# Fewer warm-up products ahead of the transposes, two more around them, and one load of x on another queue

## The chip, the cores and the metric

One Trainium2 chip, all 8 cores. Each core computes the outputs of 512 tokens; the cores don't talk to each other. The metric is the device time of the slowest core, in microseconds (us), as the median of several executions.

## The reference

One layer with attention and a mixture of experts beside it, on x of 4 batches x 1024 tokens x 128 features, all in float32:

```python
xn = _layernorm(x, axis=-1)
x = x + _L0_attn_ref(xn, Wq, Wkv_down, Wk_up, Wv_up, Wo) + _L0_ffn_ref(xn, router_w, router_b, w1, w2)
...
q = (x @ Wq.T).reshape(b, t, N_HEADS, HEAD_DIM)
kv_latent = x @ Wkv_down.T
k = (kv_latent @ Wk_up.T).reshape(b, t, N_HEADS, HEAD_DIM)
v = (kv_latent @ Wv_up.T).reshape(b, t, N_HEADS, HEAD_DIM)
attn = jax.nn.softmax(jnp.einsum('bqhd,bkhd->bhqk', q, k) * scale, axis=-1)
...
logits = x @ router_w + router_b
h = jax.nn.gelu(jnp.einsum('btd,edf->ebtf', x, w1), approximate=False)
y = jnp.einsum('ebtf,efd->ebtd', h, w2)
out = jnp.einsum('bte,ebtd->btd', gates[..., :E], y) + gates[..., E:] * x
```

There are 8 heads of 32 features, 8 experts of 512 hidden features (all are computed, the gates of the top two of nine logits weight them) and a latent of 64 features for keys and values.

## The kernel before

A core takes 512 own tokens (half a batch) for the queries and the experts, and all 1024 tokens of its batch for keys and values. So it loads x in three pieces, one tile being 128 tokens: tiles 0 and 1 (L236, on SP's queue), tiles 2 and 3 (L336, on ScalarE's queue), and the "other half", tiles 4 to 7 (L239, on SP's queue, the fourth transfer there, behind the router's weights, L237, and the query weights, L238). Behind it on SP follow the key and value weights `kvw` (L240, L241) and the experts' weights (L242 onwards).

The start of the program, about 12 us long, goes so. VectorE computes mean and variance of each tile (L481, L484), ScalarE makes the inverse deviation out of it by a logarithm and an exponential (L342, L344), and both normalise: VectorE tiles 0, 1, 2, 4, 5 (L489), ScalarE tiles 3, 6, 7 (L369). TensorE turns each tile (`turn_x`, L672: pieces 0 and 1 are two own tiles each, piece 2 the four of the other half), ScalarE copies the turned piece to `xf` (L349). TensorE's order is written out by hand: warm-up products, `turn_x(0)`, `turn_x(1)`, the router's four small products (L684), the two query products (L738), `turn_x(2)`, a transpose of the key and value weights (L813), the first expert's first product (L700), the latents (L745) and so on. Each instruction waits on semaphores for its inputs.

The warm-up products multiply a tile of ones by itself, 128 x 128 by 128 columns, in float32; their results are never read. In the trace each of them stands as two matmul records; a 128-column transpose is one record, and a 512-column product of float32 two.

After the start TensorE works through 36 steps of experts, interleaved with score products for the row maxima, and then through attention; each core's program is the same.

Of the kernel before, what the change touches and what calls it, by code (L numbers as in the profile page):

```python
# [5 lines left out]
B, T, D = 4, 1024, 128  # L6
# [3 lines left out]
W = B * T // CORES  # L10
TT = T // 128
OT = W // 128
# [4 lines left out]
S = E * FC  # L17
EPS = 1e-5
SCALE = HD ** -0.5
WARM_UPS = 11  # L20
PB = 8

ACT_NORMS = (3, 6)
# [12 lines left out]
UP = (0, 1)  # L36
# [57 lines left out]
def count(u):  # L94

    return READ.index(u) + 1


def build(nc, x_d, xT_d, w_d, kvw_d, const_d, out_d):
    gates_d = nc.dram_tensor("gates_d", (E1 * OT, 128), fp32, kind="Internal").ap()  # L100
    ctx = ExitStack()
    with ctx:
        def sb(name, shape, dt=fp32, at=ctx):
            return at.enter_context(nc.sbuf_tensor(name, shape, dt))

        def sem(name):
            return ctx.enter_context(nc.semaphore(name))

        ident = sb("ident", [128, 128])
        ones = sb("ones", [128, 128])  # L110
# [23 lines left out]
        with ExitStack() as part:  # L134
# [9 lines left out]
            x = sb("x", [128, TT, D], at=part)  # L144
# [22 lines left out]
        psum = ctx.enter_context(nc.psum_tensor("psum", [128, 8, W], fp32))  # L167

        x_in = [sem(f"x_in{i}") for i in range(3)]
# [61 lines left out]
        @block.sync  # L231
        def _(sp):
            def load_expert(e):
                sp.dma_start(w_f[:, e, :], w_d[e]).then_inc(w_in[e], 16)

            sp.dma_start(x[:, 0:2, :], own[0]).then_inc(x_in[0], 16)  # L236
            sp.dma_start(const[:, QW + WOW:CONST], const_d[:, QW + WOW:CONST]).then_inc(router_in, 16)  # L237
            sp.dma_start(const[:, 0:QW], const_d[:, 0:QW]).then_inc(wq_in, 16)  # L238
            sp.dma_start(x[:, OT:TT, :], x_d[W:T].rearrange("(p t) d -> p t d", p=128)).then_inc(x_in[2], 16)  # L239
            sp.dma_start(kvw[0:R], kvw_d).then_inc(kvw_in, 16)  # L240
            sp.dma_start(kvw[R:2 * R, D + 128:D + 2 * H * HD], kvw_d[:, D + 128:D + 2 * H * HD]).then_inc(kvw_in, 16)  # L241
            sp.dma_start(w_f[:, 0, 0:F], w_d[0][:, 0:F]).then_inc(w_in[0], 16)  # L242
            sp.dma_start(w_f[:, 0, F:2 * F], w_d[0][:, F:2 * F]).then_inc(w2_first, 16)
            load_expert(1)

            sp.wait_ge(up_done, 2)
            load_expert(2)
            sp.wait_ge(ones_set, 1)
            sp.dma_start(kst[3 * HD:3 * HD + 1, :, :, :].rearrange("p g h t -> p (g h t)").bitcast(fp32),
                         ones[0:G * HG * T // 128, :]).then_inc(ones_in, 16)  # L250
            sp.dma_start(acc[:, :], xT_d).then_inc(res_in, 16)
            def stack(dst, high_low, g, rows):
                for h in range(HG):
                    for row, r in enumerate(rows):
                        sp.dma_start(dst[HD * row:HD * (row + 1), g, h, :].bitcast(fp32),
                                     high_low[r][HD * h:HD * (h + 1), g, :].bitcast(fp32)).then_inc(stacked[g], 16)

            sp.wait_ge(gatesT_set, 1)
            sp.dma_start(gates_d, gatesT).then_inc(gates_out, 16)
            sp.wait_ge(gates_out, 16)  # L260
            rows = gates_d.rearrange("(e t) p -> e (t p)", t=OT)
            for i, (a, b) in enumerate(GBC):
                sp.dma_start(gbc[:, a:b, :],
                             rows[a:b].rearrange("e n -> (e n)").partition_broadcast(128)).then_inc(gbc_in[i], 16)
                if i < 2:
                    load_expert(3 + i)
            sp.wait_ge(aux_read, count(("k", 1)))
            for g in range(G):
                for i, (dst, high_low, rows) in enumerate(((qst, (q_hi, q_lo), (0, 0, 1)), (kst, (k_hi, k_lo), (0, 1, 0)))):
                    e = 5 + 2 * g + i  # L270
                    if e < E:
                        sp.wait_ge(up_done, FC * (e - 3) + 1)
                        load_expert(e)
                    stack(dst, high_low, g, rows)
            sp.dma_start(const[:, QW:QW + WOW], const_d[:, QW:QW + WOW]).then_inc(wo_in, 16)
            for g in range(G):
                sp.wait_ge(maxT_set, g + 1)
                sp.dma_start(qst[3 * HD:3 * HD + 1, g, :, :].rearrange("p h w -> p (h w)").bitcast(fp32),
                             maxT[:, g, :].bitcast(fp32)).then_inc(max_in[g], 16)
            sp.wait_ge(res_set, 1)  # L280
            sp.dma_start(out_d[:, HALF[0]], acc[:, HALF[0]]).then_inc(out_done, 16)
            sp.wait_ge(out_done, 32)
# [51 lines left out]
        @block.scalar  # L334
        def _(act):
            act.dma_start(x[:, 2:OT, :], own[1]).then_inc(x_in[1], 16)  # L336
            nc.scalar.preload_act_table_set("natural_log_exp_and_others")

            def inverse_deviations(i):
# [41 lines left out]
            def unit(kind, g=0, *_):  # L381

                if kind == "q":
                    act.wait_ge(q_ready, 1)
                    nc.scalar.copy(q_hi[:, :, :], psum[:, AUX:AUX + 2, :]).then_inc(unit_hi_set, 1)
                elif kind == "k":
                    act.wait_ge(k_ready, g + 1)
                    nc.scalar.copy(k_hi[:, :, W * g:W * g + W],
                                   psum[:, K_BANKS[g]:K_BANKS[g] + 2, :]).then_inc(unit_hi_set, 1)
                elif kind == "v":  # L390
                    act.wait_ge(v_ready, 1)
                    nc.scalar.copy(v[:, 0:4, :].rearrange("p (b t) d -> p b (t d)", b=2),
                                   psum[:, AUX:AUX + 2, :]).then_inc(v_read, 1)
# [262 lines left out]
        def _(pe):  # L656
            pe.wait_ge(ones_set, 1)

            def turn_x(piece):
                pe.wait_ge(ident_set, 1)  # L660
                cols, bank, at = X_PIECES[piece]
                first = cols.start // 128
                for j in range((cols.stop - cols.start) // 128):
                    t = first + j
                    half = t // OT
                    before = OT - ACT_NORMS[0] if half else 0
                    if t >= ACT_NORMS[half]:
                        pe.wait_ge(xn_act, before + t - ACT_NORMS[half] + 1)
                    else:
                        pe.wait_ge(xn_set, t + 1 - before)  # L670
                    to = slice(j, W // 2, 2) if t < OT else slice(128 * j, 128 * j + 128)
                    last = nc.tensor.transpose(psum[:, bank, to], x[:, t, :], ident[:, :])  # L672
                last.then_inc(x_turned, 1)

            for _ in range(WARM_UPS):
                nc.tensor.matmul(psum[:, UP[0], 0:128], ones[:, :], ones[:, :], start=True, stop=True)
            turn_x(0)
            turn_x(1)

            def router():  # L680
                pe.wait_ge(router_in, 16)
                for t in range(OT):
                    pe.wait_ge(xf_set, t // 2 + 1)
                    last = nc.tensor.matmul(psum[:, LOGITS_BANK, RWP * t:RWP * t + E1], xf[:, 128 * t:128 * t + 128],  # L684
                                            const[:, QW + WOW:QW + WOW + E1], start=True, stop=True)
                last.then_inc(logits_set, 1)
# [244 lines left out]
```

## Time and profile before

| | us |
|---|---|
| median of 3 runs | 120.05 |
| the runs | 119.31 to 120.11 |
| the profiled execution's own time | 119.38 |
| its span, slowest core (core 1) | 117.5 |
| spans of all cores | 116.4 to 117.5 |
| TensorE (PE) busy, core 1 | 112.2 (95%) |
| VectorE (DVE) busy | 88.8 (76%) |
| ScalarE (ACT) busy | 81.4 (69%) |
| GpSimd (POOL) busy | 56.0 (48%) |

The profile comes from one execution; a span goes from the first to the last instruction of a core, and the execution's own time has 1.9 us more around it. Engines carry the names PE (TensorE's matmuls), PEld (its weight loads), DVE, ACT, POOL and SP; a q behind the name means an issued transfer. L684 is line 684 of the kernel. All times of a timeline count from the span's start. A matmul record's length holds its way through the array too, so records of a row overlap; the pace is the distance from one start to the next.

### The profile page before, as it was taken

The numbers are of one execution on the slowest core, as the hardware profiler recorded it, in microseconds if no ns is written. First come the engines' busy times: TensorE is split into PE (matmuls) and PEld (weight loads), VectorE is DVE, ScalarE is ACT, GpSimd is POOL, SyncE is SP. The second block draws the span as 40 slices with busy tenths as digits, with TensorE's granted clock in tenths as the row PEclk, the third lists the DMA queues.
The fourth block names the chain that finished last, engine by engine and source line by source line (L and its number), as shares of the span: only waits on it lengthen the run. The fifth ranks groups of instructions, "written<-read, shape, count | busy, mean of one in ns | idle before, by whom it ended". The sixth has DMA issues, their size and how long they took to land.

```text
span 117.5 us, 1610 instructions; the slowest of 8 cores (116.4 to 117.5 us)
## 1 busy us (share of the span) xinstructions
PE 112.2 (95%) x555; PEld 61.0 (52%) x555; DVE 88.8 (76%) x100; ACT 81.4 (69%) x128; POOL 56.0 (48%) x52
## 2 busy tenths in 40 slices
PE   6998999999999999999999999989999999999990
PEld 6863334554675757666566565653343433243350
DVE  0646886247977987888878788837999999989941
ACT  4337997593764847648466576379989989899440
POOL 2000042429599899999999999992000000000000
PEclk9999999999999999999999999999999999999999
DMA  3796045059999899963798000000000000000002
GB/s 78 119 218 257 0 138 150 35 166 276 323 416 283 244 250 227 269 173 89 168 218 200 29 0 3 0 0 11 0 0 0 0 0 0 6 0 0 0 0 89
DMA packets 5832, 13.03 MB, mean 111 GB/s; under 512 B 1340, under 2 KB 2304, under 8 KB 5824
## 3 DMA queue, kind: packets, MB, share of 16 engines
q1 hardware_dynamic: 5536, 12.66, 39.2%
q10 hardware_dynamic: 288, 0.26, 0.6%
q8 instruction: 4, 0.07, 0.3%
q14 instruction: 4, 0.03, 0.1%
HBM read 7.87 MB, written 0.28 MB: 69 GB/s over the span
## 4 chain that ended last, share of the span: by engine, by line
PE 84%; DMA 5%; DVE 5%; ACT 3%; SPq 1%; issue 1%
PE psum L804 15%; PE psum L841 13%; PE psum L215 11%; PE psum L217 9%; PE psum L216 9%; PE psum L726 8%; PE psum L782 6%; DMA x<-x_dram 5%; PE psum L700 3%; PE psum L855 2%; DVE halfmax L566 2%; PE psum L864 2%; PE psum L767 2%; PE psum L756 2%; PE psum L745 1%; DVE k_lo L493 1%
## 5 line engine op out<-in xcount | busy, mean ns | idle before, releaser
L566 DVE TENSOR_REDUCE halfmax<-psum 128x4 f32<-128x2048 f32 x16 | 36.7, 2293 | 9.8 <-PE psum L782 9.7
L454 ACT ACTIVATE P<-psum 128x1024 f32<-128x1024 f32 x32 | 30.7, 1029 | 4.0 <-PE psum L804 3.7
L294 POOL TENSOR_TENSOR w_lo<-w_f,w_hi 128x512 fp32r<-128x512 f32 (+1 forms) x14 | 16.7, 1208 | 23.1 <-ACT w_hi L355 19.8
L294 POOL TENSOR_TENSOR h_lo<-hf,h_hi 128x512 fp32r<-128x512 f32 x21 | 26.4, 1293 | 0.0
L635 DVE TENSOR_TENSOR sums<-sums,P 128x2048 f32<-128x2048 f32 (+1 forms) x12 | 25.3, 2114 | 1.3 <-ACT P L454 0.3
L403 ACT ACTIVATE hf<-psum 128x512 f32<-128x512 f32 x32 | 19.2, 601 | 6.1 <-PE psum L217 5.4
L402 ACT ACTIVATE h_hi<-psum 128x512 fp32r<-128x512 f32 x21 | 12.6, 602 | 11.9 <-PE psum L217 11.9
L804 PE MATMUL psum<-qst,kst 97*128 97x512 f32 x64 | 19.5, 424 | 0.2 <-ACT P L454 0.2
L804 PEld LDWEIGHTS psum<-qst,kst 97*128 97x128 f32 x64 | 10.8, 188 | 13.4 <-ACT P L454 9.8
L841 PE MATMUL psum<-P,v 128*32 128x512 f32 x128 | 16.8, 603 | 0.0
L215 PE MATMUL psum<-xhi,w_lo 128*128 128x512 f32 x28 | 14.4, 514 | 0.0
L726 PE MATMUL psum<-hf,w_f 128*128 128x512 f32 x22 | 11.5, 606 | 0.0
L217 PE MATMUL psum<-xlo,w_hi 128*128 128x512 f32 x28 | 11.1, 396 | 0.0
L216 PE MATMUL psum<-xhi,w_hi 128*128 128x512 f32 x28 | 11.0, 393 | 0.0
L310 POOL TENSOR_TENSOR acc<-acc,yg 128x512 f32<-128x512 f32 x8 | 10.4, 1296 | 0.4
L215 PE MATMUL psum<-h_hi,w_lo 128*128 128x512 f32 x21 | 9.1, 432 | 0.0
L216 PE MATMUL psum<-h_hi,w_hi 128*128 128x512 f32 x21 | 8.3, 393 | 0.0
L217 PE MATMUL psum<-h_lo,w_hi 128*128 128x512 f32 x21 | 8.2, 393 | 0.0
L782 PE MATMUL psum<-k_hi,q_hi 32*128 32x512 f32 x64 | 8.1, 495 | 0.1
L215 PEld LDWEIGHTS psum<-xhi,w_lo 128*128 128x128 f32 x28 | 5.3, 188 | 4.8 <-issue 3.5
L782 PEld LDWEIGHTS psum<-k_hi,q_hi 32*128 32x128 f32 x64 | 3.1, 181 | 6.9 <-DVE halfmax L566 4.0
L589 DVE TENSOR_TENSOR yg<-psum,gbc 128x512 f32<-128x512 f32 x8 | 5.5, 684 | 1.2 <-POOL acc L310 1.1
(95 smaller groups left out, 120.5 us busy)
## 6 DMA issues: line engine op xcount, KB each, us to landing
w_f<-w_dram SPq DMA_DIRECT2D x7, 512.0 KB, 7.1
kst<-k_hi SPq DMA_DIRECT2D x16, 128.0 KB, 2.7
gbc<-gates_d SPq DMA_DIRECT2D x2, 768.0 KB, 11.8
qst<-q_hi SPq DMA_DIRECT2D x16, 64.0 KB, 3.4
kst<-k_lo SPq DMA_DIRECT2D x8, 128.0 KB, 2.7
w_f<-w_dram SPq DMA_DIRECT2D x2, 256.0 KB, 6.3
gbc<-gates_d SPq DMA_DIRECT2D x1, 512.0 KB, 9.6
qst<-q_lo SPq DMA_DIRECT2D x8, 64.0 KB, 3.2
```

What stands on the lines that cost most here:

```text
L215: nc.tensor.matmul(out, w_lo, m_hi, start=start, stop=False)
L216: nc.tensor.matmul(out, w_hi, m_hi, start=False, stop=False)
L217: return nc.tensor.matmul(out, w_hi, m_lo, start=False, stop=stop)
L294: return nc.gpsimd.tensor_tensor(out, whole, high.bitcast(fp32), ALU.subtract)
L403: nc.scalar.activation(hf[:, e % 2, c, :], src, ACT.Gelu).then_inc(gelu_done, 1)
L454: nc.scalar.activation(P[i % PB][:, 2 * pair:2 * pair + 2, :], psum[:, bank:bank + 2, :], ACT.Exp, scale=SCALE).then_inc(drained, 1)
L566: nc.vector.reduce_max(halfmax[:, g, kh, :, qt], psum[:, AUX:AUX + HG, :], AX.X).then_inc(aux_read, 1)
L635: nc.vector.tensor_tensor(sums[:, g, :, cols], before[:, :, cols], P[i % PB][:, :, cols], ALU.add).then_inc(dve_sums, 1)
L726: last = nc.tensor.matmul(out, w_f[:, e, F + 128 * c:F + 128 * c + 128], hf[:, e % 2, c, :], start=c == 0, stop=c == FC - 1)
L782: last = nc.tensor.matmul(psum[:, AUX + h, :], q_hi[rows, g, 128 * qt:128 * qt + 128], k_hi[rows, g, W * kh:W * kh + W], start=True, stop= ...
L804: last = nc.tensor.matmul(psum[:, RING[turn % 3] + j, :], kst[:, g, 2 * pair + j, 128 * c:128 * c + 128], qst[:, g, 2 * pair + j, :], star ...
L841: last = nc.tensor.matmul(psum[rows, PS_O[g], :], v[:, c, 128 * g + HD * h:128 * g + HD * h + HD], P[i % PB][:, h, :], start=c == 0, stop= ...
```

## The change

The eleven warm-up products at the head of TensorE's program become nine; one stands between `turn_x(0)` and `turn_x(1)`, and one behind `turn_x(1)`, ahead of the router. The load of the other half of x leaves SP's queue, and is issued by ScalarE behind its load of tiles 2 and 3 and ahead of its first table load.

```diff
-WARM_UPS = 11
+WARM_UPS = (9, 1, 1)
...
             sp.dma_start(const[:, 0:QW], const_d[:, 0:QW]).then_inc(wq_in, 16)
-            sp.dma_start(x[:, OT:TT, :], x_d[W:T].rearrange("(p t) d -> p t d", p=128)).then_inc(x_in[2], 16)
             sp.dma_start(kvw[0:R], kvw_d).then_inc(kvw_in, 16)
...
             act.dma_start(x[:, 2:OT, :], own[1]).then_inc(x_in[1], 16)
+            act.dma_start(x[:, OT:TT, :], x_d[W:T].rearrange("(p t) d -> p t d", p=128)).then_inc(x_in[2], 16)
             nc.scalar.preload_act_table_set("natural_log_exp_and_others")
...
-            for _ in range(WARM_UPS):
-                nc.tensor.matmul(psum[:, UP[0], 0:128], ones[:, :], ones[:, :], start=True, stop=True)
+            def warm_up(n):
+
+                for _ in range(n):
+                    nc.tensor.matmul(psum[:, UP[0], 0:128], ones[:, :], ones[:, :], start=True, stop=True)
+
+            warm_up(WARM_UPS[0])
             turn_x(0)
+            warm_up(WARM_UPS[1])
             turn_x(1)
+            warm_up(WARM_UPS[2])
```

TensorE's program begins like this before (`psum<-ones` are the warm-ups, `psum<-ident,x` the transposes of x, `psum<-const,xf 128x9` the router, `psum<-xf,const` the queries, `psum<-ident,yg` the key and value weights' transpose, `psum<-xf,w_f` the first expert):

```order
L676 MATMUL psum<-ones 128x128 x11
L672 MATMUL psum<-ident,x 128x128 x4
L684 MATMUL psum<-const,xf 128x9 x4
L738 MATMUL psum<-xf,const 128x512 x2
L672 MATMUL psum<-ident,x 128x128 x4
L813 MATMUL psum<-ident,yg 128x64
L700 MATMUL psum<-xf,w_f 128x512
```

and like this after the change, where the lines behind the warm-ups carry numbers that are 6 higher:

```order
L678 MATMUL psum<-ones 128x128 x9
L672 MATMUL psum<-ident,x 128x128 x2
L678 MATMUL psum<-ones 128x128
L672 MATMUL psum<-ident,x 128x128 x2
L678 MATMUL psum<-ones 128x128
L690 MATMUL psum<-const,xf 128x9 x4
L744 MATMUL psum<-xf,const 128x512 x2
L672 MATMUL psum<-ident,x 128x128 x4
L819 MATMUL psum<-ident,yg 128x64
L706 MATMUL psum<-xf,w_f 128x512
```

Two products went from the head to places between and behind the own transposes; the rest stands as it did.

ScalarE's program, from its start (`x<-x_dram` are the loads of x, `rstd` the inverse deviations):

```order
-L336 DMA x<-x_dram 128x256
+L335 DMA x<-x_dram 128x256
+L336 DMA x<-x_dram 128x512
 L337 ACT_TABLE_LOAD
 L342 ACTIVATE rstd<-mv,eps 128x2
```

One transfer more is issued ahead of the table load. SP's program, from its second transfer (`const` holds router and query weights, `yg` at this time `kvw`, `w_f` the experts' weights):

```order
 L237 DMA const<-consts_dram 128x18
 L238 DMA const<-consts_dram 128x256
-L239 DMA x<-x_dram 128x512
-L240 DMA yg<-kvw_dram 64x640
-L241 DMA yg<-kvw_dram 64x384
+L239 DMA yg<-kvw_dram 64x640
+L240 DMA yg<-kvw_dram 64x384
+L241 DMA w_f<-w_dram 128x512
```

The key and value weights and all that follows stand one place further ahead there.

## Rows read from the trace of the kernel before

**Rows 1.** Spans by core: us from first to last instruction, mean granted TensorE clock.
```profile
...
core 1: 117.5 us, clock 1.000
...
core 4: 116.4 us, clock 0.999
core 5: 117.4 us, clock 0.997
```

**Rows 2.** Chain that ended last, core 1, first 25 us: start us, us, what.
```profile
...
2.11 5.77 DMA x<-x_dram
```

**Rows 3.** Timeline, core 1, TensorE: start us, us, what [idle before <-releaser].
```profile
...
1.05 4.59 PE L676 MATMUL psum<-ones 128*128 128x128 f32 x22 [1.05 <-DVE ones L473]
5.79 0.49 PE L672 MATMUL psum<-ident,x 128*128 128x128 f32 x2
6.45 0.51 PE L672 MATMUL psum<-ident,x 128*128 128x128 f32 x2 [0.16 <-DVE x L489]
6.98 1.06 PE L684 MATMUL psum<-const,xf 128*128 128x9 f32 x8
7.89 1.96 PE L738 MATMUL psum<-xf,const 128*128 128x512 f32 x4
10.35 0.90 PE L672 MATMUL psum<-ident,x 128*128 128x128 f32 x4 [0.50 <-DVE x L489]
...
11.38 1.12 PE L700 MATMUL psum<-xf,w_f 128*128 128x512 f32 x2
```

**Rows 4.** Timeline, core 4: ScalarE, VectorE, TensorE.
```profile
...
1.06 5.06 PE L676 MATMUL psum<-ones 128*128 128x128 f32 x22 [1.06 <-DVE ones L473]
...
3.79 0.30 ACT L342 ACTIVATE rstd<-mv,eps 128x2 f32<-128x2 f32 x1 [1.32 <-DVE mv L484]
...
4.36 0.60 DVE L489 TENSOR_SCALAR x<-x,mv,rstd 128x128 f32<-128x128 f32 x2
...
5.91 1.06 PE L672 MATMUL psum<-ident,x 128*128 128x128 f32 x4
...
7.10 1.03 PE L684 MATMUL psum<-const,xf 128*128 128x9 f32 x8
...
7.98 1.96 PE L738 MATMUL psum<-xf,const 128*128 128x512 f32 x4
...
10.52 1.13 PE L700 MATMUL psum<-xf,w_f 128*128 128x512 f32 x2
```

**Rows 5.** Timeline, core 1, VectorE: statistics of the other half.
```profile
...
7.90 0.87 DVE L481 BATCH_NORM_STATS2 stats<-x 128x6 f32<-128x128 f32 x4 [1.60 <-DMA x<-x_dram]
```

**Rows 6.** Timeline, core 5: VectorE and TensorE.
```profile
...
7.82 0.87 DVE L481 BATCH_NORM_STATS2 stats<-x 128x6 f32<-128x128 f32 x4 [1.89 <-DMA x<-x_dram]
...
11.30 0.30 PEld L700 LDWEIGHTS psum<-xf,w_f 128*128 128x128 f32 x2
```

**Rows 7.** Timeline, core 1: transfers issued, and ScalarE's table load.
```profile
...
0.75 0.41 ACTq L336 DMA_DIRECT2D x<-x_dram  x1
...
1.19 1.28 ACT L337 ACT_TABLE_LOAD   x1 [1.19 <-PEq L924]
...
2.11 0.43 SPq L239 DMA_DIRECT2D x<-x_dram  x1
```

**Rows 8.** Line L238 (query weights), core 1: issue, and time to landing.
```profile
...
L238 SPq DMA_DIRECT2D const<-consts_dram x1: 429/429/429, 1.6 to 1.6; - x1
...
DMA to landing us min/median/max: 4.7/4.7/4.7
```

**Rows 9.** Line L242 (first expert's w1), core 2: issue, and time to landing.
```profile
...
L242 SPq DMA_DIRECT2D w_f<-w_dram x1: 586/586/586, 3.8 to 3.8; - x1
...
DMA to landing us min/median/max: 6.6/6.6/6.6
```

**Rows 10.** Busy time by stretch, core 1: us, then busy us (x records).
```profile
...
24.00:60.00 36.00, 35.90 (x160) 21.91 (x158) 28.58 (x18) 22.90 (x45) 32.37 (x28) 1.00 0.85 241
```

**Rows 11.** Line L676 (warm-ups), core 4: duration ns min/median/max, first and last start.
```profile
...
L676 PE MATMUL psum<-ones x22: 421/421/582, 1.1 to 5.7; 128*128 128x128 f32 x22
```

## The prediction

> **What bounds the kernel now.** I read first the spans of the cores [rows 1], because the metric is the slowest of eight: cores 1 and 5 (117.5 and 117.4 us) stand a full microsecond behind core 4 (116.4). The chain that ended last, on core 1, names where that starts: it hangs for 5.77 us, from 2.11 to 7.88, on the load of the other half of x [rows 2]; VectorE's statistics of it follow at 7.90 [rows 5]. Then I read TensorE's timeline on core 1 [rows 3]. My milestone is the start of the first expert product (L700), after which nothing of the change acts: 11.38 us. From there to the end of the span it is 106.1 us on core 1 (117.5 - 11.38), 106.1 on core 5 (117.4 - 11.30) and 105.9 on core 4 (116.4 - 10.52) [rows 1, 3, 4, 6]. What the start loses therefore arrives at the end undiminished; between 24 and 60 us TensorE is busy for 35.90 of 36 us [rows 10], and nothing there gives time back.
>
> Two ways lead to the milestone, and the later one decides. **The x way:** from the statistics to L700 it is 3.48 us on core 1 (7.90 to 11.38) and 3.48 on core 5 (7.82 to 11.30) [rows 3, 5, 6]: statistics, two small ScalarE steps, four normalisations, four transposes with waits between them. **The TensorE way:** from the start of the query products (L738) to L700 it is 2.54 us on core 4 (7.98 to 10.52), where x had long been ready and the four transposes ran without a wait [rows 4]. On core 1 it would have given 7.89 + 2.54 = 10.43; x made it 11.38. So x costs the slowest core 0.95 us, and TensorE stands idle 0.50 us at 10.35 for it [rows 3].
>
> **The moved load.** On SP it is the fourth transfer and is issued at 2.11; on ScalarE's queue it comes second, behind one that is issued at 0.75 for 0.41 us, so at about 1.19, where the table load stands now: 0.92 us earlier [rows 7]. On SP the kvw loads and everything behind them are issued one slot (0.47 us) earlier. ScalarE's table load, 1.28 us long, moves from 1.19 to about 1.6 and ends at 2.9; the first function begins at 3.79 on core 4, whose tokens come first, so I cost it at nothing; that cover is 0.9 us [rows 4, 7]. What the transfer gains in landing is not shown by any row, for before had only 128 KB on ScalarE's queue. Bounds: below nothing, if kvw and weights now share the engines with it, by 0.3 us for that half transfer more (my estimate); above, 1.5 us, if it lands where the query weights ahead of it landed: they were issued at 1.64 and took 4.7 us, to 6.3, against 7.88 [rows 2, 8]. I take 0.9, the issue time, which also lies between. VectorE could use all of it: it had waited 1.60 us at 7.90 [rows 5]. The x way on core 1 then gives 7.90 - 0.9 + 3.48 = 10.48.
>
> **The warm-up products.** A product is two records. At the low clock a record takes 0.21 us (core 4: 22 in 5.06 us less the 0.42 that the last one's length adds, none shorter than 421 ns), at the high one 0.11 (eight router records in 1.06 us, the last 0.26 long) [rows 3, 4, 11]. On core 4 the low clock (1.2 GHz by this pace) lasts until behind the own transposes, which end about 6.97, and the router at 7.10 runs at 2.4 GHz; on core 1 the clock rises within the warm-ups, whose 22 records take 4.59 us there against 5.06 [rows 3, 4]. (The mean granted clock of 0.999 on core 4 [rows 1] can't hold this start, so I go by the pace of the records.) Eleven products at the low clock run from 1.05 to 5.9 and hold back the transposes: 5.91 on core 4, though VectorE had its first tile ready at 4.7 [rows 4]. Nine end at 4.89, 0.85 us earlier (4 x 0.21). The one between the transposes costs 0.22 at the high clock: core 1 has a hole there from 6.02 to 6.45 while it waits for VectorE, so it is free; at the low clock it is 0.43. The one behind them falls into the wait for ScalarE's copy (6.74 to 6.98 on core 1) [rows 3]: free at the high clock, up to 0.43 at the low one.
> Core 4 at the low clock: transposes from 4.89, then 0.43 four times, to 6.6; router 6.7, the clock up at about 7; query products at 7.6, milestone 10.15, against 10.52. Core 1 at the high clock: 10.43, as before. Core 1's tokens with core 4's clock: 5.79 + 4 x 0.43 = 7.5, router 0.9, 8.4, milestone 10.94.
>
> **The sum.** The clock's rise differs from core to core, so on the slowest of eight the milestone lies between 10.48 (x way) and 10.94 (late tokens and late clock together); I take 10.8, nearer the upper end, because the slowest counts. Another floor is the first expert's weights: issued about 3.8, 6.6 us to landing on core 2, 10.4 [rows 9]; it does not bind. 11.38 - 10.8 = 0.6 us gained. The profiled execution took 119.38, so 118.8 of its own; the median shown is 120.05, so 119.5.
>
> **Rivals.**
> *The clock rises late (slower).* On the cores shown TensorE was busy without a pause from 1.05 until its clock rose. Now core 1 would stand idle from 4.89 to 5.79, still at the low clock if its rise had not come by then. If the rise is put off by that pause into the middle of router and query products, then on core 1: 7.5, router at the low clock 8 x 0.21 = 1.7, then the 2.54 of the TensorE way and 0.43 more for each of two of the four query records that still run at the low clock (0.85 in place of 0.43 us): 12.6; a core with tokens 0.3 us earlier 12.3. That is 0.9 to 1.2 us behind 11.38: 121.0 or 121.2. It decides wherever pause and low clock meet. For it: core 4 shows that a core can be at the low clock until 7 us, and on the slower tokens such a core has the pause. Against it: the pause is under a microsecond, and the one of 0.50 us before 10.35 left the clock up: the first expert product's two records behind it take 1.12 us, as on core 4 [rows 3, 4]. The Trainium skill (TensorE: Matmul & The Clock Gate, Part 1) says that the default is the throttled clock and that activity releases it; by this rule the pause speaks against the change.
> *Nothing gained by the queue.* If the 16 engines are what x waits for, it lands at 7.88 as before, and the x way leaves 11.38: 120.05. For it: the kvw loads take its place on SP and run beside it. The Trainium skill (DMA: Bandwidth & Descriptors, Issuing engines are not separate DMA queues) says that transfers of all queues run on the same engines and only issue time is saved. Against it: its 5.77 us are long for 256 KB, and it no longer stands behind the query weights.
> *The query weights become late.* They now share with x. If the two change places, they land at 7.9 instead of 6.3, just when core 1 begins its query products (7.89) [rows 3, 8]; with 0.3 us more of contention the milestone is 8.2 + 2.54 = 10.74, still not behind 10.8. A core at the low clock until then pays nothing. So 119.5 to 119.8.
>
> **Chances.** Forecast 0.48; late clock 0.32; no gain 0.12; weights late 0.08. The likeliest one's own range: from 10.43 at the milestone to no more than 11.1, that is 0.95 to 0.3 gained, 119.1 to 119.8. The whole range takes in the late clock at its upper price, 121.2, and on the other side a median whose x landed later than in this profile (the executions shown spread over 0.8 us): 118.8. Over 1% (1.2 us, about what a measurement of this kernel can tell from no change) is no less than the highest price above; only landings later than the profiled one make it faster by so much (0.15), only a late clock on the latest core slower (0.13); 0.72 within.
>
> **What would show it.** Right: VectorE's wait before the statistics of the other half ends at about 7.0 or earlier on cores 1 and 5; the nine products end by 4.9; L706 (the old L700) starts at 10.4 to 10.9 on all cores, with 106 us behind it. Late clock: a core whose router or query records keep 0.21 or 0.85 us spacing, and L706 behind 12. Nothing gained: statistics at 7.9 still. The prediction is wrong in its base if the 106 us behind the milestone change.

## The result, and the profile after

The changed kernel takes 121.07 us (median of 5 runs, 120.62 to 122.31), the kernel before on the same chip 119.62 (119.31 to 120.11): a ratio of 1.0117, 95% interval 1.0083 to 1.0151. It is slower by 1.2%, where 119.5 us were predicted. A ratio given here leaves out runs that lie more than 1.5% above the fastest of the same kernel (of the changed kernel's repetition below it keeps five of 12), while medians and counts leave out only the runs of 132 us and more, in which two or more cores ran at a mean granted clock near 0.83.

The profiled execution took 120.66 us. Its spans and mean granted clocks show two cores apart from the rest:

```profile
...
core 0: 118.9 us, clock 0.980
core 1: 116.6 us, clock 1.000
core 2: 117.4 us, clock 0.994
core 3: 117.0 us, clock 0.993
core 4: 118.7 us, clock 0.986
core 5: 116.7 us, clock 0.994
```

Core 1, the slowest before [rows 1], is now among the fastest, 0.9 us shorter. Cores 0 and 4 are 1.3 us and more behind all others, and they alone have a mean clock below 0.99. The other four runs say the same: in each, one or two cores stand at 118.8 to 120.5 us with a mean clock of 0.972 to 0.986, the others at 117.7 at most.

TensorE's timeline on core 0, the slowest (start us, us, what), answers to the one shown of before [rows 3]:

```profile
...
1.05 4.08 PE L678 MATMUL psum<-ones 128*128 128x128 f32 x18 [1.05 <-DVE ones L473]
6.12 0.49 PE L672 MATMUL psum<-ident,x 128*128 128x128 f32 x2 [0.99 <-DVE x L489]
6.45 0.39 PE L678 MATMUL psum<-ones 128*128 128x128 f32 x2
6.78 0.51 PE L672 MATMUL psum<-ident,x 128*128 128x128 f32 x2
7.12 0.39 PE L678 MATMUL psum<-ones 128*128 128x128 f32 x2
7.34 1.01 PE L690 MATMUL psum<-const,xf 128*128 128x9 f32 x8
8.21 3.66 PE L744 MATMUL psum<-xf,const 128*128 128x512 f32 x4
11.71 0.60 PE L672 MATMUL psum<-ident,x 128*128 128x128 f32 x4
...
12.44 1.12 PE L706 MATMUL psum<-xf,w_f 128*128 128x512 f32 x2
```

and this is the granted clock (the last number but two) in four stretches of the same core:

```profile
...
4.00:8.00 4.00, 3.01 (x21) 2.62 (x20) 3.52 (x20) 2.26 (x8) 0.00 (x0) 1.00 0.78 186
8.00:8.50 0.50, 0.50 (x5) 0.50 (x5) 0.07 (x1) 0.37 (x2) 0.00 (x0) 0.77 0.74 258
8.50:11.50 3.00, 3.00 (x4) 1.06 (x4) 2.43 (x13) 1.11 (x3) 0.00 (x0) 0.50 0.50 201
11.50:12.50 1.00, 1.00 (x7) 0.56 (x5) 0.83 (x5) 0.15 (x1) 0.00 (x0) 0.91 0.00 0
```

The clock had risen shortly before the end of the nine warm-ups: their 18 records take 4.08 us, where six cores need 4.11 or 4.21 and 4.21 is the low clock throughout. (The 1.00 of the first stretch can't show this; the column reads 1.00 ahead of a first rise too.) Then TensorE stood idle for 0.99 us, to 6.12, and waited for VectorE's normalising. It ran the transposes, the two added products and the router at the high clock, and then, from 8.3 to 11.7 us, the chip granted half of it. The query products (L744, L738 before) take 3.66 us where they took 1.96 [rows 3]. L706 starts at 12.44; on core 4, with the same course, at 12.06. The six other cores start it at 10.11 to 10.47. Of the eight, those two had paused for 0.99 and 0.83 us behind the warm-ups, the six others for 0.59 at most. This is core 1:

```profile
...
5.49 0.49 PE L672 MATMUL psum<-ident,x 128*128 128x128 f32 x2 [0.33 <-DVE x L489]
...
7.58 1.96 PE L744 MATMUL psum<-xf,const 128*128 128x512 f32 x4
9.38 0.60 PE L672 MATMUL psum<-ident,x 128*128 128x128 f32 x4
...
10.11 1.12 PE L706 MATMUL psum<-xf,w_f 128*128 128x512 f32 x2
```

The load of the other half of x did what it was moved for, and more. VectorE's statistics of it (the first of these rows is core 1's, the second core 5's) begin at 6.01 and 5.93, where they began at 7.90 and 7.82 [rows 5, 6], and nothing is waited for. Those were the two latest cores before; on the mean of all eight the load lands 1.5 us earlier (issued at 1.2 and landed 4.5 us later, in place of 2.1 and 5.1). The rows after the change:

```profile
...
6.01 0.87 DVE L481 BATCH_NORM_STATS2 stats<-x 128x6 f32<-128x128 f32 x4
```

```profile
...
5.93 0.86 DVE L481 BATCH_NORM_STATS2 stats<-x 128x6 f32<-128x128 f32 x4
```

Yet from L706 to the end of the span it is now 106.5 us on core 1 (116.6 - 10.11) where it had been 106.1, 106.4 on core 0 (118.87 - 12.44), and 106.9 on core 3 (117.0 - 10.14). The way from L706 to the issue of the last write did not grow: 103.8 us on core 1 (113.9 - 10.11) against 103.9 (115.3 - 11.38). What grew is that last transfer. Here are the issue of the second write of the output, and the times from issue to landing of both writes (the smallest and the largest number are the two), core 1, before and then after:

```profile
...
L461 ACTq DMA_DIRECT2D outT<-acc x1: 350/350/350, 115.3 to 115.3; - x1
...
DMA to landing us min/median/max: 1.7/1.7/1.8
```

```profile
...
L461 ACTq DMA_DIRECT2D outT<-acc x1: 344/344/344, 113.9 to 113.9; - x1
...
DMA to landing us min/median/max: 1.7/2.0/2.4
```

The first write, on SP's queue, takes 1.7 us in both. The other, on ScalarE's, took 1.8 us before (2.0 on core 3) and takes 2.4 now, from 2.3 to 2.8 over the eight cores.

### The profile page after: what moved, and what is told of

It reads as the page before. It is cut to its first block, busy times and chain, and to the rows that moved or that the text cites. A ratio compares the mean times of both kernels' runs of the same rounds, so it can differ in the third digit from the quotient of the medians.

```text
span 118.9 us, 1610 instructions; the slowest of 8 cores (116.6 to 118.9 us)
## 1 busy us (share of the span) xinstructions
PE 112.8 (95%) x555; PEld 61.5 (52%) x555; DVE 88.8 (75%) x100; ACT 81.2 (68%) x128; POOL 55.6 (47%) x52
## 4 chain that ended last, share of the span: by engine, by line
PE 87%; DVE 5%; DMA 3%; ACT 2%; issue 0%
PE psum L810 15%; PE psum L847 13%; PE psum L215 11%; PE psum L217 9%; PE psum L216 9%; PE psum L732 8%; PE psum L788 6%; PE psum L744 3%; DMA x<-x_dram 3%; PE psum L706 3%; PE psum L861 2%; DVE halfmax L566 2%; PE psum L870 2%; PE psum L773 2%; PE psum L762 2%; PE psum L751 1%
## 5 line engine op out<-in xcount | busy, mean ns | idle before, releaser
L402 ACT ACTIVATE h_hi<-psum 128x512 fp32r<-128x512 f32 x21 | 12.6, 601 | 12.0 <-PE psum L217 11.9
L810 PEld LDWEIGHTS psum<-qst,kst 97*128 97x128 f32 x64 | 10.8, 188 | 13.4 <-ACT P L454 9.8
L309 POOL TENSOR_TENSOR acc<-acc,yg 128x512 f32<-128x512 f32 x8 | 10.4, 1299 | 0.4
## 6 DMA issues: line engine op xcount, KB each, us to landing
gbc<-gates_d SPq DMA_DIRECT2D x2, 768.0 KB, 11.7
```

Of the source, the lines that this page charges most:

```text
L810: last = nc.tensor.matmul(psum[:, RING[turn % 3] + j, :], kst[:, g, 2 * pair + j, 128 * c:128 * c + 128], qst[:, g, 2 * pair + j, :], star ...
```

## The experiments

At this point theory P was: what is lost is lost to the pause behind the warm-ups, after which a clock that has risen can fall back. Its rival Q: the moved load is what opens the pause, by making the own tokens later. And T, on the end: ScalarE's queue is slower at the end because of the moved load. Every kernel here is timed against the kernel before on its own chip: 119.75, 119.64 and 119.63 us (medians of the three rounds of kernels), never above 120.4 in the 84 runs that count. A core "lost its clock" where its mean granted clock is 0.986 or less, or where its span is 119 us or more because the clock rose late.

| kernel | warm-ups | other half of x | median us (runs) | runs above 120.4 | ratio, 95% interval |
|---|---|---|---|---|---|
| changed kernel, again | 9, 1, 1 | ACT, second | 121.88 (12) | 8 | 1.0005, 0.997 to 1.004 |
| a_load_only | 11, 0, 0 | ACT, second | 119.96 (9) | 4 | 0.9993, 0.9954 to 1.0031 |
| b_warm_only | 9, 1, 1 | SP | 119.85 (12) | 2 | 0.9999, 0.998 to 1.0019 |
| c_11_1_1 | 11, 1, 1 | ACT, second | 119.42 (12) | 0 | 0.9974, 0.9956 to 0.9993 |
| d_7_1_1 | 7, 1, 1 | ACT, second | 122.27 (6) | 6 | 1.0223, 1.0191 to 1.0255 |
| e_out_on_sp | 11, 1, 1 | ACT, second | 119.49 (12) | 0 | 0.999, 0.9974 to 1.0006 |
| f_router_on_act | 11, 0, 0 | SP | 119.83 (12) | 5 | 1.0028, 1.0001 to 1.0054 |
| g_load_behind_table | 9, 1, 1 | ACT, behind the table | 119.15 (9) | 3 | 0.9948, 0.9929 to 0.9967 |
| h_11_1_1_behind_table | 11, 1, 1 | ACT, behind the table | 119.30 (12) | 0 | 0.9982, 0.9961 to 1.0003 |
| i_two_on_act | 11, 1, 1 | ACT, first | 119.06 (11) | 0 | 0.9942, 0.9916 to 0.9969 |
| j_11_1_1_sp | 11, 1, 1 | SP | 119.61 (12) | 0 | 0.9996, 0.9975 to 1.0016 |
| k_own_later | 11, 1, 1 | ACT, second | 124.92 (5) | 5 | 1.0446, 1.0388 to 1.0504 |

### The two parts of the change apart

The load alone:

```diff
-WARM_UPS = (9, 1, 1)
+WARM_UPS = (11, 0, 0)
```

> Eleven warm-up products at the head as before, none between or behind; only the load of the other half of x is moved to ScalarE's queue. Theory P (the loss is the pause that two products fewer leave behind the warm-ups; a clock that had risen falls back about three microseconds later): the clock keeps up on all or nearly all cores, x is no longer waited for, L706's place starts at 10.2 to 10.9 on every core; 118.8 to 119.3, faster than before by 0.4 to 0.8 us. Theory Q (the moved load runs beside the own tokens and makes them later, and this is what opens the pause): own tokens land later by 0.2 us or more on the mean, some core still pauses and falls to the low clock, 120.3 or more.

Neither theory came out clean. Five of nine runs are at 118.9 to 120.0, about the gain that was predicted, and four at 120.5 to 122.7, with a core that lost its clock. In the profiled one core 4 did, behind a pause of 1.05 us that eleven products left too, since its own tokens were late; TensorE's rows:

```profile
...
1.05 4.29 PE L678 MATMUL psum<-ones 128*128 128x128 f32 x22 [1.05 <-DVE ones L473]
6.40 0.49 PE L672 MATMUL psum<-ident,x 128*128 128x128 f32 x2 [1.05 <-DVE x L489]
...
7.59 1.66 PE L690 MATMUL psum<-const,xf 128*128 128x9 f32 x8
9.10 3.76 PE L744 MATMUL psum<-xf,const 128*128 128x512 f32 x4
```

Core 1 of the same execution lost it too, behind a pause of only 0.25 us and a hole of 0.17 between its transposes, about what core 5 of the kernel before has (0.19 and 0.17) with no loss:

```profile
...
5.85 0.49 PE L672 MATMUL psum<-ident,x 128*128 128x128 f32 x2 [0.25 <-DVE x L489]
...
7.95 3.41 PE L744 MATMUL psum<-xf,const 128*128 128x512 f32 x4
```

A long pause is therefore not the only way to the loss.

The warm-ups alone:

```diff
             sp.dma_start(const[:, 0:QW], const_d[:, 0:QW]).then_inc(wq_in, 16)
+            sp.dma_start(x[:, OT:TT, :], x_d[W:T].rearrange("(p t) d -> p t d", p=128)).then_inc(x_in[2], 16)
...
             act.dma_start(x[:, 2:OT, :], own[1]).then_inc(x_in[1], 16)
-            act.dma_start(x[:, OT:TT, :], x_d[W:T].rearrange("(p t) d -> p t d", p=128)).then_inc(x_in[2], 16)
```

> Nine, one and one warm-up products as after the change, but the other half of x stays on SP's queue. Theory P: the pause is there without the moved load; one core or more falls back to 1.2 GHz behind it, L706's place there behind 12.0; 120.5 to 121.3, no better than the whole change. Theory Q: without the moved load the own tokens come in time and the clock stays up: 119.3 to 120.0, as before.

The median is 0.1 us above before, as Q has it. But the clock was lost here too: two runs at 121.6 and 121.7, and in four more one core at 118.0 to 118.2 with a mean clock of 0.983 to 0.986. The kernel before has such cores as well (8 of its 28 runs beside these, at 117.9 to 118.3 us). So a lost clock is no news of the change, but it got more frequent: one core or more lost it in 20 of 84 runs of the kernel before, in 4 of 9 with the load alone, in 6 of 12 with the warm-ups alone and in 13 of 17 with both. And it got dearer. With x on SP's queue a clock that falls back costs 0.5 to 0.9 us on the slowest core, since there x is waited for about one microsecond anyway; with x early and the slow last write such a core stands at 118.7 and more. The runs are too few to give each half of the change its share. A pause of one length does not always lose the clock either. Core 4 of this kernel had one of 0.86 us, and its query products ran in 1.96 us:

```profile
...
1.05 3.69 PE L678 MATMUL psum<-ones 128*128 128x128 f32 x18 [1.05 <-DVE ones L473]
5.60 0.49 PE L672 MATMUL psum<-ident,x 128*128 128x128 f32 x2 [0.86 <-DVE x L489]
...
7.70 1.96 PE L744 MATMUL psum<-xf,const 128*128 128x512 f32 x4
```

### The number at the head

Eleven at the head and the two added ones, load moved:

```diff
-WARM_UPS = (9, 1, 1)
+WARM_UPS = (11, 1, 1)
```

> Eleven warm-up products at the head, one between the transposes, one behind, load moved. Theory P: the pause is as short as before the change, the two added products hide in waits where the clock is high and cost up to 0.9 us where it is low: 119.0 to 119.8. If instead the products between and behind are what costs, it is slower than the eleven alone by 0.4 us or more.

No core of the 12 runs lost its clock (96 cores, none under 0.99), and the runs lie within 118.88 and 119.67. It is 0.3% faster than before, interval 0.1 to 0.4%. The two added products did no harm: against the load alone they took away the losses. They fill the hole between the own transposes and the one ahead of the router. Seven at the head:

```diff
-WARM_UPS = (9, 1, 1)
+WARM_UPS = (7, 1, 1)
```

> Seven warm-up products at the head, so a pause of 1.5 us or more behind them, load moved. Theory P: more cores fall back or rise late than with nine: 121.0 to 122.5. Theory Q (the number at the head does not matter): the same as with nine, 121.0 within 0.3 us, or faster, since the transposes are held back by nothing.

As P has it: all six runs at 121.7 to 122.8. In the profiled one a single core keeps its clock (116.4 us); two fall back after a rise, and on the five others router and query products run at the low clock (1.71 or 1.72 us and 3.57 to 3.76 us), with L706 at 13.07 to 13.71.

The changed kernel was run once more beside other kernels:

> The changed kernel once more, beside the others on their chip. If the first measurement holds: 120.5 to 121.5, with at least one core in nearly every run that has fallen to the low clock (its mean granted clock 0.97 to 0.986, its span 118.5 or more). If that was the chip's: 119.5 to 120.0 as with the warm-ups alone changed.

The first measurement holds, and is worse: eight of 12 runs at 120.6 to 122.5. The four others (118.9 to 119.9) show what the change gives where the clock holds. The profile shows the other form of the loss, on core 3: a clock that does not rise at all before about 14 us.

```profile
...
1.05 4.21 PE L678 MATMUL psum<-ones 128*128 128x128 f32 x18 [1.05 <-DVE ones L473]
6.16 0.66 PE L672 MATMUL psum<-ident,x 128*128 128x128 f32 x2 [0.89 <-DVE x L489]
...
7.88 1.72 PE L690 MATMUL psum<-const,xf 128*128 128x9 f32 x8
9.45 3.76 PE L744 MATMUL psum<-xf,const 128*128 128x512 f32 x4
13.01 1.06 PE L672 MATMUL psum<-ident,x 128*128 128x128 f32 x4
...
14.20 1.12 PE L706 MATMUL psum<-xf,w_f 128*128 128x512 f32 x2
```

The nine warm-ups run at the low clock to the end (4.21 us), the pause comes while it is still low, and router (1.72 us, where 1.0 is usual), query products and the four transposes of the other half all run at 1.2 GHz; only L706 (1.12 us) is at the high one. L706 starts at 14.20, and the span is 120.6: this form costs 1.8 us more than the fall on core 0. It is the form of the seven runs of this repetition at 121.8 to 122.5, and no kernel with eleven products at the head shows it, save k below, whose tokens are late.

The products at the head, the added ones and all loads as before:

```diff
-WARM_UPS = 11
+WARM_UPS = (11, 1, 1)
```

> Eleven, one and one warm-up products, all loads as before the change: the two added products alone. Theory P: the falls of the clock that show in 8 of 28 runs of the kernel before (one core at 118.0 to 118.3, mean clock 0.982) are gone; the runs around 120.1 with them; otherwise no change, since x is still waited for: median 119.4 to 119.7. If the added products cost by themselves: 119.9 or more.

As expected, no core lost its clock in 12 runs (the kernel before has it in 6 of 25 beside it), and the median is the same, because x is still waited for; L706 starts at 11.42 on the slowest core.

### The pause itself

Thirteen products, and the own tokens made later on purpose:

```diff
-            sp.dma_start(x[:, 0:2, :], own[0]).then_inc(x_in[0], 16)
             sp.dma_start(const[:, QW + WOW:CONST], const_d[:, QW + WOW:CONST]).then_inc(router_in, 16)
+            sp.dma_start(x[:, 0:2, :], own[0]).then_inc(x_in[0], 16)
```

> Eleven, one and one warm-up products, load moved, and on SP's queue the router's 9 KB ahead of the first own tokens, which so are issued 0.45 us later. Theory P: it is the length of the pause between warm-ups and transposes that decides, so with the same thirteen products the pause reaches that of the changed kernel (0.5 to 1.3 us), and cores lose the clock again: runs of 120.5 and more in a third or more of the executions, median 119.8 to 121.5. Rival (what decides is the number of products): no such run, median 119.9, all of it the 0.45 us.

The tokens came much later than by 0.45 us. VectorE's first statistics start at 5.32 to 7.11 on five cores of the profiled run (5.87 on core 3, the row below, and 7.11 on core 7) and at 3.90 to 4.27 on the three others; no core of any other profile has them behind 4.48. So the dose was larger than meant, and the effect is too: 124.3 to 125.8, up to six cores of a run at 0.966 to 0.971.

```profile
...
5.87 0.49 DVE L481 BATCH_NORM_STATS2 stats<-x 128x6 f32<-128x128 f32 x2 [4.86 <-DMA x<-x_dram]
```

```profile
...
1.05 4.53 PE L678 MATMUL psum<-ones 128*128 128x128 f32 x22 [1.05 <-DVE ones L473]
7.80 0.50 PE L672 MATMUL psum<-ident,x 128*128 128x128 f32 x2 [2.21 <-DVE x L489]
...
9.33 1.72 PE L690 MATMUL psum<-const,xf 128*128 128x9 f32 x8
10.90 3.76 PE L744 MATMUL psum<-xf,const 128*128 128x512 f32 x4
```

The same number of products as in c, the same load, and a pause of 2.21 us. The clock costs core 3 about 0.7 us in the router and 1.8 in the query products; the rest of its delay is the late tokens themselves. The five cores with late tokens paused for 1.32 to 2.92 us and all lost the clock, the three others for 0.38 at most and kept it. So the number of products alone does not hold the clock; a long pause behind them loses it.

All profiles of the study, 14 with eight cores each, say the same. Of the 16 cores that paused for 0.83 us or more between the warm-ups and the first transpose, 15 lost the clock, by a fall or a late rise; of the 96 with a shorter pause three did (0.25, 0.67 and 0.77 us).

### When the load is issued

Nine, one, one, and the load behind the table load:

```diff
-            act.dma_start(x[:, OT:TT, :], x_d[W:T].rearrange("(p t) d -> p t d", p=128)).then_inc(x_in[2], 16)
             nc.scalar.preload_act_table_set("natural_log_exp_and_others")
+            act.dma_start(x[:, OT:TT, :], x_d[W:T].rearrange("(p t) d -> p t d", p=128)).then_inc(x_in[2], 16)
```

> Nine, one, one warm-up products; the other half of x on ScalarE's queue, issued behind its table load at about 2.5 us and not at 1.2, so that it isn't in flight beside the first of the own tokens. Theory Q (the moved load delays the own tokens, which lengthens TensorE's pause): own tokens land by 3.9 on all cores, falls of the clock get as rare as with the warm-ups alone changed, 119.6 to 120.1. Theory P (the pause of the nine is all there is to it): as often as in the changed kernel, 120.5 to 121.5.

Six of nine runs are at 118.9 to 119.3; three are at 122.3 to 122.7, clock lost. But this kernel does not test Q, because the load was not issued later. ScalarE's queue issued it at 1.22 beside the running table load, where the changed kernel has it at 1.18 (core 3):

```profile
...
1.19 1.28 ACT L336 ACT_TABLE_LOAD   x1 [1.19 <-PEq L930]
...
1.22 0.42 ACTq L337 DMA_DIRECT2D x<-x_dram  x1
```

What moved is the table load, from 1.66 to 1.19. In its transfers the kernel is the changed one again, and three losses in nine runs, against eight in 12 on the same chip, are within what chance gives. With eleven ahead:

> Eleven, one and one warm-up products, and the other half of x on ScalarE's queue behind the table load. Theory P (fewer products ahead are what loses the clock): no core falls or rises late, no run above 119.9, median 119.2 to 119.5. If runs of 120.5 or more still come, the clock is lost for another reason than the products.

No loss, 119.15 to 119.76, as P has it; the load is issued at 1.21 here too, so this is c once more. The rest of Q, that the moved load makes the own tokens later on some cores, has signs for it and no proof. On core 0 after the change VectorE's first statistics start at 4.20, and 9 of the 64 cores of the eight profiles with the load second on ScalarE's queue and the own tokens first on SP's have them behind 3.96; none of the 32 cores of the four profiles with the load on SP's does. The means differ by less than 0.1 us (3.62 against 3.54).

### The last write

The output's second half from SP's queue:

```diff
             sp.dma_start(out_d[:, HALF[0]], acc[:, HALF[0]]).then_inc(out_done, 16)
+            sp.wait_ge(res_set, 2)
+            sp.dma_start(out_d[:, HALF[1]], acc[:, HALF[1]]).then_inc(out_done, 16)
...
-            act.wait_ge(res_set, 2)
-            act.dma_start(out_d[:, HALF[1]], acc[:, HALF[1]]).then_inc(out_done, 16)
```

> Eleven, one, one warm-up products, load moved, and the second half of the output written from SP's queue, not from ScalarE's. Theory T (the moved load makes ScalarE's queue slower for the transfer it issues at the end: 2.4 us to landing in place of 1.8): the second half lands 1.8 us after its issue, the way from L706's place to the end is 106.0 to 106.2 again in place of 106.6, 118.7 to 119.0, that is 0.5 to 0.7 us below the same kernel with the write on ScalarE's queue. If the write is slow for another reason (all eight cores ending closer together, say), it stays at 2.4 us and 119.4.

A miss: 119.49, no better than c. On SP the second write takes 1.9 to 3.2 us over the eight cores. This kernel told nothing of ScalarE's queue. The kernel before, with the router's weights moved in the place of x:

```diff
-            sp.dma_start(const[:, QW + WOW:CONST], const_d[:, QW + WOW:CONST]).then_inc(router_in, 16)
...
             act.dma_start(x[:, 2:OT, :], own[1]).then_inc(x_in[1], 16)
+            act.dma_start(const[:, QW + WOW:CONST], const_d[:, QW + WOW:CONST]).then_inc(router_in, 16)
```

> The kernel before, with the router's 9 KB moved to ScalarE's queue as its second transfer; the other half of x stays on SP's. Theory T1 (a third transfer on ScalarE's queue, of whatever size, makes its last one slow): the output's second half takes 2.4 us to landing, span 0.5 us longer than before. Theory T2 (it is the 256 KB or the x load itself): 1.8 us, as before; 119.3 to 119.9.

9 KB in place of 256 KB do the same to the last write, core 1:

```profile
...
L461 ACTq DMA_DIRECT2D outT<-acc x1: 353/353/353, 114.6 to 114.6; - x1
...
DMA to landing us min/median/max: 1.8/2.2/2.7
```

So it is a third transfer on that queue that goes with the slow write, and not the size of the one added. And the cores with a lost clock, 118.0 or so before, stand at 118.4 to 118.9 here, and in one run at 120.7: the same loss, and the slower end behind it. The counter-test keeps the load on ScalarE's queue and takes the own tokens off it:

```diff
             sp.dma_start(x[:, 0:2, :], own[0]).then_inc(x_in[0], 16)
+            sp.dma_start(x[:, 2:OT, :], own[1]).then_inc(x_in[1], 16)
...
-            act.dma_start(x[:, 2:OT, :], own[1]).then_inc(x_in[1], 16)
             act.dma_start(x[:, OT:TT, :], x_d[W:T].rearrange("(p t) d -> p t d", p=128)).then_inc(x_in[2], 16)
```

> Eleven, one and one warm-up products; both loads of own tokens on SP's queue, only the other half of x and, at the end, the output's second half on ScalarE's. Theory T1 (a third transfer on ScalarE's queue lands 0.6 us later than a second one would): the output's second half takes 1.8 us to landing, and the way from L706's place to the end is 106.0 to 106.2 us. The second own tokens are issued 0.4 us later; VectorE wants them 0.5 us behind their landing, so at most 0.1 us is lost there. 118.7 to 119.1. Rival: the 256 KB of x on the queue are what slows its last transfer: 2.4 us, 119.4.

The last write, core 1, is at its old pace:

```profile
...
L461 ACTq DMA_DIRECT2D outT<-acc x1: 350/350/350, 115.0 to 115.0; - x1
...
DMA to landing us min/median/max: 1.7/1.7/1.8
```

All profiles but that of e, whose write is on SP's queue, sort by this count: where the write is the second transfer on ScalarE's queue it takes 1.7 to 2.0 us (before, b, i and j, 32 cores), where it is the third 2.1 to 2.8 (nine profiles, 72 cores). This is the kernel with the lowest median: 118.76 to 119.42, no core lost, 0.58% below before (interval 0.31 to 0.84%). It even pays for it ahead: the other half of x now lands (4.7 on core 1) before the second part of the own tokens, for which VectorE waits 0.24 us, and TensorE pauses 0.40 us:

```profile
...
5.37 0.49 DVE L481 BATCH_NORM_STATS2 stats<-x 128x6 f32<-128x128 f32 x2 [0.24 <-DMA x<-x_dram]
```

```profile
...
1.05 5.06 PE L678 MATMUL psum<-ones 128*128 128x128 f32 x22 [1.05 <-DVE ones L473]
6.52 0.50 PE L672 MATMUL psum<-ident,x 128*128 128x128 f32 x2 [0.40 <-DVE x L489]
...
11.28 1.12 PE L706 MATMUL psum<-xf,w_f 128*128 128x512 f32 x2
```

From L706 it is 105.9 us (117.15 - 11.28).

## Why the prediction was wrong

The forecast was 119.5 us (faster by 0.6 on its sum), the result 121.07, slower by 1.2%. By its own steps:

**That the start bounds, and that its loss arrives undiminished: right.** Cores that gained or lost at L706 kept it through TensorE's work. "The 106 us behind the milestone" were wrong at one end, by a step that was not in the sum: the moved transfer is the second on ScalarE's queue and makes the output's write the third, and this lands 0.5 to 1.0 us later (f and i tie it to the count; why the count matters is open). The working counted what the load's move does to the transfers issued beside it, and not to the last one of that queue, 113 us later.

**The moved load: right in kind, small in size.** It was taken at 0.9 us and bounded by 1.5. On cores 1 and 5 the statistics start 1.9 us earlier, and the mean landing over eight cores is 1.5 us earlier. The query weights took 5.3 us in place of 4.7 on core 1 and landed at 6.9, before the query products at 7.58, so they were not late.

**The nine products, and the two others, where the clock holds: right in kind.** The records of the nine end at 4.92 to 5.26. The 4.89 of the prediction does not follow from its own numbers (0.85 less than 5.9 is 5.05). The transposes' start is then set by the tokens, and L706 starts at 10.11 to 10.47 where 10.4 to 10.9 was said and 10.8 was taken. In its good runs the kernel does take 118.9 to 119.9, around the forecast of 119.5, but by two misses that cancel: the milestone is 0.3 to 0.7 us earlier than the sum has it, and the last write lands 0.5 to 1.0 us later.

**The step that failed is the choice between forecast and rival.** "The pause is under a microsecond", and the one of 0.50 us ahead of 10.35 "left the clock up": this was the ground on which the late clock got 0.32. But a pause under a microsecond is enough. In the two profiles of the changed kernel the four cores that paused for 0.83 to 1.03 us all lost the clock, and the twelve that paused for 0.59 at most all kept it; the 0.50 was no measure for 0.9. And one such core is enough for a slow execution: 20 of 136 cores of the changed kernel lost the clock, one in seven, which put 13 of 17 executions above 120.4. As far as its text shows, the prediction took the slowest of eight into account for the milestone, but weighed the loss by what a single core would do.

**The rival's price agrees with the result, but by luck.** It gave 121.0 to 121.2; measured 121.07. It had the rise put off, with the router and two of the four query records at the low clock, and the milestone at 12.6. A late rise does occur (core 3 of the repetition), but there all four query records and the next transposes stay at the low clock, the milestone is 14.20 and the executions take 121.8 to 122.5. The result's own profile shows the other form, which no step had: a clock that had risen within the warm-ups falls back three microseconds later, behind the pause, and takes 1.7 us out of the query products. Core 0's sum: query products at 8.21, 2.54 us to L706, 1.70 for the half clock, together 12.45 (12.44 in the row); 106.4 behind it, of which the slower write is a part, make 118.9.

With seven products ahead six of six runs lost the clock, with eleven, one and one none of 59 did (c, e, h, i and j). The Trainium skill (TensorE: Matmul & The Clock Gate, Part 1) says that activity releases the throttled clock; these runs agree. The load of x was issued 0.9 us earlier and landed 1.5 us earlier on the mean. By the Trainium skill (DMA: Bandwidth & Descriptors, Issuing engines are not separate DMA queues) only the time of the issue is saved, so here the measurement decides against it; that the other half of x no longer stands behind the query weights is a likely reason, which no run isolates.

## What to carry to other kernels

Warm-up products have to reach to the moment at which the slowest core's real work can start: here a pause of 0.83 us or more behind them cost 15 of 16 cores the high clock for the products that follow, on whichever core had the latest data, and the slowest of eight sets the time. Two products more, put into waits, cost nothing measurable; nine at the head in place of eleven cost 1.4% (121.07 against 119.42) and, in the repetition, more. When a transfer is moved to another queue, look at the last transfer of that queue too; and where an execution's time has two bands, count runs beside the median.

## What was not expected of the hardware

- A 128 KB write at the end of the program that is the third transfer on ScalarE's queue takes 2.1 to 2.8 us from issue to landing, whether the transfer added ahead of it has 9 KB (2.4 to 2.7) or 256 KB; as the second it takes 1.7 to 2.0, in the kernel before and in b, i and j. Why is open. The write as the second of two at the end of SP's queue took 1.9 to 3.2 us as well.
- TensorE's clock fell back to 1.2 GHz after rising, while the engine was running the router's products without a gap, some three microseconds behind the end of the first warm-up stretch, and rose again at 11.7 us. Of two cores with pauses of 0.83 and 0.86 us (core 4 after the change, core 4 of b) one lost it and one did not, and core 1 of a lost it behind 0.25 us. What tells them apart was not settled.
- A transfer that stands behind the table load in ScalarE's program is not held up by it: it was issued at 1.22 us, 0.03 us after the start of a table load of 1.28 us (g; 1.21 in h).
- With 9 KB moved ahead of the first own tokens on SP's queue (k), VectorE's first statistics started at 5.32 to 7.11 us on five of eight cores, where their issue moved by 0.45; in all other profiles they start at 2.92 to 4.48.
